# First attention: the second pass over wanted query columns only, in 10 chunks, and four heads of a 16-row tile in one maximum

## The chip, the cores and the metric

The kernel runs on all eight NeuronCores of one Trainium2 chip; cores 0 to 3 share one die, 4 to 7 the other. Each core works on its own share of the output, and no core waits for another. The metric is the device time in microseconds of the slowest core. A core has five engines with a program each: TensorE (PE, matmuls), VectorE (DVE), ScalarE (ACT), GpSimd (POOL) and SyncE (SP, which issues most DMAs). They wait for each other by semaphores only. TensorE writes to PSUM, eight banks of 512 float32 a partition.

## The reference, cut to what matters

Four images of 64 channels and 56 x 56 pixels go through a windowed attention, 32 text tokens are appended (N = 3168 rows an image), and then come an attention over all rows (the first attention, the one changed here), a mixture of six experts, a second attention and a mixture of eight. The first attention is:

```python
h, d = (HEADS, HEAD_DIM)            # 4 heads of 16
qkv = jnp.einsum('bnc,oc->bno', x, W_qkv) + b_qkv
q, k, v = (qkv[0], qkv[1], qkv[2])  # [B, h, N, d]
attn = jnp.einsum('bhnd,bhmd->bhnm', q, k) * SCALE
attn = jax.nn.softmax(attn, axis=-1)
out = jnp.einsum('bhnm,bhmd->bhnd', attn, v)
```

## The kernel before

**Stages.** `phase_a` is the windowed attention, `phase_t` the first attention (some 245 to 1018 us), `phase_f` the six experts, `phase_c` and `phase_d` the rest. `phase_t` holds keys and values of three images (three slots) and computes the rows of four lists of queries: 5, 5, 13 and 5 tiles of 128 columns (`TILES`), 28 tiles or 3584 columns. Lists 0 and 1 hold 528 wanted rows each, list 2 holds 1632 and list 3 again 528; the remaining columns are repeated rows that nobody needs. The last tile of lists 0, 1 and 3 (tiles 4, 9, 27) so has 16 wanted rows. List 3's keys and values are gathered by GpSimd into the slot that list 0 used (line 656), after the first two chunks.

**The key, value and query projections** come first. Queries of lists 0 and 1 are made among the key chunks. GpSimd gathers the rows of a list, one indirect DMA a tile (line 650), and raises `q_in[list]`. Those of lists 2 and 3 (six groups, `LATE`) are made later, in between first-pass items: at unit `late_unit(n) = 60 + 4 * n` TensorE transposes a group (`turn_queries`, line 698, which waits for all of its list's gathers) and projects the group before (`queries`, line 705).

**The first pass** finds for each query and head the maximum score. Its work is a list of *items*. For a tile there are 28 units (4 heads x 7 pieces of at most 454 keys): TensorE multiplies 128 queries by 454 keys into one of three PSUM banks (line 735, `RING = 3`), and VectorE takes the maximum (line 918). When a tile's units are done, VectorE makes the negated maximum in three bf16 parts by five small operations (lines 902 to 910), placed behind the next tile's first five units. A *row item* then turns it into rows by four small matmuls (line 741), and VectorE copies these under the queries, as three more contraction rows (line 927, "Qs"). The row item of tile t stands in the list ahead of unit 8 (`ROWS_AFTER`) of tile t + 1. There are 784 units and 28 row items, 812 items.

**The second pass** makes the exponentials and the product. A *chunk* is a run of query columns, 384 or 256 wide (`CHUNKED` counts its tiles), 11 chunks. For each of the 25 key tiles, a *step*: TensorE computes the scores of four heads with the maximum subtracted, in two pairs (line 751, banks 0 to 3), ScalarE takes the exponential of a pair into `prob` in SBUF (line 1031), and TensorE multiplies with the values of the step before, the four heads side by side on 32-column strips of the array in float32 (line 763, bank 4). After 25 steps ScalarE copies the chunk's result out (line 1036). So there are 275 steps.

**The order.** TensorE's order of scores, products and items is written out in one loop. Between the matmuls of a step it issues items up to `first + int(PACE * weight)`, where the weight is the number of tile columns of all steps so far; that is the pace at which the first pass runs ahead in the second. Before a chunk it must have issued every item up to the row item of the chunk's last tile, and it waits until VectorE has read them:

```python
ready = lambda c: at["rows", (CH_[c][2] + CH_[c][3]) // P - 1, 0] + 1
items_to(ready(0))
...
for c in range(nchunk):
    items_to(ready(c))
    pe.wait_ge(mu_free, ready(c))
```

With `CHUNKED` as it is, `first` is 95, item 95 being the first behind tile 2's row item.

Of the kernel before, what the change touches and what calls it, by code (L numbers as in the profile page):

```python
# [382 lines left out]
KU = 454  # L383
NU = -(-N // KU)
RING = 3
PACE = 1.19
ROWS_AFTER = 8
ROWS = 6 * D0
M0 = ROWS
# [18 lines left out]

SLOT = (2, 1, 0, None)
TILES = (5, 5, RT, 5)  # L410
CHUNKED = ((3, 2), (2, 3), (3, 3, 3, 2, 2), (3, 2))
QT = sum(TILES)
QA = QT * P
R0 = TILES[0] + TILES[1]
# [47 lines left out]
    sp.wait_ge(s["in"], 48)  # L462


def phase_t(nc, io, XH, hT, Ks, V, Qs, rows, G, consts, eps, later):

# [3 lines left out]
    with ExitStack() as ctx:  # L472
# [13 lines left out]
        kparts = upper[:, 3 * QA:3 * QA + 3 * N].rearrange("p (a n) -> p a n", a=3)  # L486
        wq, wk, wv, turn, ident, row_of, k_row_of, v_row_of = (consts[n] for n in CONSTS)
        identh = sb("identh", [P, P], BF16)

        sq = sb("sq", [P, 2, 3, C])  # L490
        rest = sb("rest", [P, 2, QC])
# [6 lines left out]
        nsp = sb("nsp", [P, 2, G0, 3], BF16)  # L498

        O = XH[:, 0:QA]  # L500
        prob = rows[:].rearrange("p t a c -> p (t a c)")[:, 0:2 * G0 * QC].rearrange("p (s h n) -> p s h n", s=2, h=G0)
        pb = ctx.enter_context(nc.psum_tensor("t_ps", [P, 8, 512], F32))
        FW, QTURN, QPROJ, KEY, BW, VAL = (0, 1), 2, 3, (4, 6), 5, 7

# [34 lines left out]

        AT = {g: s for g, s in zip(range(groups_to[1]), (per + 6, per + 7, 2 * per + 6, 2 * per + 7))}  # L540
        LATE = range(groups_to[1], n_qg)
        late_unit = lambda n: 60 + 4 * n


        CH_ = []
        for p in range(len(TILES)):
            t = sum(TILES[:p])
            s = SLOT[p] if SLOT[p] is not None else SLOT[0]
            for size in CHUNKED[p]:
                CH_.append((Ks[:, s], V[:, s], t * P, size * P))  # L550
                t += size
        nchunk = len(CH_)
        list_of = [p for p, n in enumerate(TILES) for _ in range(n)]


        UNITS = G0 * NU
        ITEMS = []
        for t in range(QT):
            for j in range(UNITS):
                if t and j == ROWS_AFTER:  # L560
                    ITEMS.append(("rows", t - 1, 0))
                ITEMS.append(("unit", t, j))
        ITEMS.append(("rows", QT - 1, 0))
# [12 lines left out]
        with nc.Block() as block:  # L576
            @block.sync
            def _(sp):
                def rows_to_dram(k):
                    flat = rows[:].rearrange("p t a c -> p t (a c)")  # L580
                    for half, (i, t0, t1) in enumerate(((HALF, 0, 3 * HALF), (per, 3 * HALF, NT - 1))):
                        sp.wait_ge(raw_ready, per * k + i)
                        sp.wait_ge(x_ready, per * k + i)
                        sp.dma_start(rows_of(k)[t0 * P:t1 * P, :].rearrange("(t q) c -> q t c", q=P), flat[:, t0:t1, :]).then_inc(
                            rows_out[half], 16)
                    sp.dma_start(rows_of(k)[t1 * P:N, :], flat[0:LAST, NT - 1, :]).then_inc(rows_out[1], 16)

                def keys_out(k):
                    for half, (i, c0, c1) in enumerate(((HALF, 0, HALF * QC), (per, HALF * QC, N))):
                        sp.wait_ge(p2_ready, per * k + i)  # L590
                        sp.dma_start(parts_of(k).rearrange("(a p) n -> p a n", a=3)[:, :, c0:c1], kparts[:, :, c0:c1]).then_inc(k_out[half], 16)

                def keys_stack(k):
                    for done in k_out:
                        sp.wait_ge(done, 16 * (k + 1))
                    src = parts_of(k).rearrange("(a h d) n -> a d h n", a=3, h=G0)
                    for r, pair in enumerate(PARTS):
                        sp.dma_start(Ks[r * D0:(r + 1) * D0, ORDER[k]], src[pair[1]]).then_inc(k_stacked[k], 16)

                def queries_out(p):  # L600
                    sp.wait_ge(q2_ready, groups_to[p])
                    cols = slice(col0[p], col0[p + 1])
                    sp.dma_start(q_parts[:, :, cols].rearrange("a p n -> p a n"), qparts[:, :, cols]).then_inc(q_out, 16)

                def queries_stack(p):
                    sp.wait_ge(q_out, 16 * (p + 1))
                    cols = slice(col0[p], col0[p + 1])
                    src = q_parts[:, :, cols].rearrange("a (h d) n -> a d h n", h=G0)
                    for r, pair in enumerate(PARTS):
                        sp.dma_start(Qs[r * D0:(r + 1) * D0, :, cols], src[pair[0]]).then_inc(q_stacked[p], 16)  # L610

                rows_to_dram(0)
                keys_out(0)
                keys_stack(0)
                rows_to_dram(1)
                queries_out(0)
                queries_stack(0)
                keys_out(1)
                keys_stack(1)
                rows_to_dram(2)  # L620
                queries_out(1)
                queries_stack(1)
                keys_out(2)
                keys_stack(2)

                sp.wait_ge(v_ready, n_ck)
                for n, s in enumerate(ORDER[1:]):
                    sp.dma_start(v_rows[n * P:(n + 1) * P, :], V[:, s].rearrange("p t h e -> p (t h e)")).then_inc(v_out, 16)
                for p in (2, 3):
                    queries_out(p)  # L630
                    queries_stack(p)

                sp.wait_ge(fw_done, n_ck)
                parts_gone(sp)
                for k, view in later.items():
                    sp.dma_start(view, io[k]).then_inc(later_in, 16)
                sp.wait_ge(later_in, 16 * len(later))
                rows_gone(sp, NS - 1)
                for done in k_stacked + q_stacked:
                    sp.wait_ge(done, SPREAD)  # L640
                sp.wait_ge(v_out, 32)

            @block.gpsimd
            def _(pool):
# [6 lines left out]
                            ap=row_of[:, t:t + 1], axis=0)).then_inc(q_in[p], 16)  # L651

                pool.wait_ge(v_out, 32)
                pool.wait_ge(pv_done, len(CHUNKED[0]) * NT)
                for h in range(G0):
                    pool.indirect_dma_start(Ks[0:ROWS, SLOT[0], h, :], None, k_parts[1], bass.IndirectOffsetOnAxis(
                        ap=k_row_of[:, h:h + 1], axis=0)).then_inc(kv_in, 16)
                pool.indirect_dma_start(V[:, SLOT[0]].rearrange("p t h e -> p (t h e)"), None, v_rows, bass.IndirectOffsetOnAxis(
                    ap=v_row_of[:, 0:1], axis=0)).then_inc(kv_in, 16)

            @block.tensor
            def _(pe):
# [58 lines left out]
                def item(n):  # L721
# [3 lines left out]
                    if kind == "unit":  # L725
                        p, h, k = list_of[t], j // NU, j % NU
                        k0, k1 = k * KU, min((k + 1) * KU, N)
                        if j == 0 and t * P == col0[p]:
# [3 lines left out]
                            else:  # L732
                                pe.wait_ge(k_stacked[ORDER.index(SLOT[p])], SPREAD)
                        K = Ks[:, SLOT[p] if SLOT[p] is not None else SLOT[0]]
                        pe.matmul(pb[:, bank, 0:k1 - k0], Qs[0:ROWS, h, t * P:(t + 1) * P], K[0:ROWS, h, k0:k1],  # L735
                                  start=True, stop=True).then_inc(mu_full, 1)
                    else:

                        pe.wait_ge(n_ready, t + 1)
                        for h in range(G0):  # L740
                            last = pe.matmul(pb[M0:M0 + 3, bank, h * P:(h + 1) * P], nsp[:, t % 2, h, :], identh[:], start=True, stop=True)
                        last.then_inc(mu_full, 1)

# [38 lines left out]
                        item(n)  # L782
                        n += 1

                ready = lambda c: at["rows", (CH_[c][2] + CH_[c][3]) // P - 1, 0] + 1
                items_to(ready(0))

                pe.wait_ge(x_ready, n_ck)
# [2 lines left out]
                for c in range(nchunk):  # L791

                    items_to(ready(c))
                    pe.wait_ge(mu_free, ready(c))
                    for s in range(NT):
                        weight += CH_[c][3] // P
                        end = first + int(PACE * weight)
                        for pair in range(2):
                            scores(c, s, pair)
                            items_to(min(n + 1, end))  # L800
                        if s:
                            product(c, s - 1)
                        items_to(end)
                    product(c, NT - 1)

            @block.vector
            def _(dve):
# [85 lines left out]
                def maxima_step(t, step):  # L893

                    if step:
                        dve.wait_ge(n_own, t * 4 + step)
                    else:
                        dve.wait_ge(mu_free, at["unit", t, UNITS - 1] + 1)
                        wait(dve, n_ready, t - 1)
                    a, b, parts = nm[:, t % 2, 0], nm[:, t % 2, 1], nsp[:, t % 2]  # L900
                    if step == 0:
                        dve.tensor_reduce(a, mx[:, t % 2], AX.X, ALU.min).then_inc(n_own, 1)
                    elif step == 1:
                        dve.tensor_copy(parts[:, :, 0], a).then_inc(n_own, 1)
                    elif step == 2:
# [6 lines left out]
                for n, (kind, t, j) in enumerate(ITEMS):  # L912
# [9 lines left out]
                    else:  # L922
                        if t == QT - 1:
                            for step in range(5):
                                maxima_step(t, step)
                        dve.wait_ge(mu_full, n + 1)
                        dve.tensor_copy(Qs[M0:M0 + 3, :, t * P:(t + 1) * P],
                                        pb[M0:M0 + 3, 5 + n % RING, :].rearrange("p (h n) -> p h n", h=G0)).then_inc(mu_free, 1)
                    for m in range(1, len(LATE) + 2):
                        if kind == "unit" and t * UNITS + j == late_unit(m):  # L930
                            if m >= 2:
# [1012 lines left out]
def build_program(shapes):  # L1944
# [3 lines left out]
    with ExitStack() as ctx:  # L1948
# [21 lines left out]
        with ExitStack() as attention:  # L1970
# [5 lines left out]
            consts["ident"] = ident  # L1976
            phase_a(nc, io, XH, hT, Ks, V, consts)
            Qs = part("Qs", [P, G0, QA], BF16)
            rows = part("rows", [P, NT, 2, C])
            phase_t(nc, io, XH, hT, Ks, V, Qs, rows, rows_G, consts, eps, later)  # L1980
        xqkv = keep("xqkv", [C + 1, XT * P])
        nmx_all = keep("nmx_all", [P, H1, RT * UT])
# [176 lines left out]
```

## Time and profile before

| | us |
|---|---|
| three runs | 1815.01, 1821.87, 1823.46 (median 1821.87) |
| the profiled execution, slowest core (core 5), first to last instruction | 1819.8 |
| core 0 in the same execution | 1779.1 |
| first attention's two passes on core 5, first item to last product | 400.6 to 1017.7 |

The page gives busy shares over the whole span; a busy TensorE is modelled from pipelined matmuls, so the timeline's starts are the safer thing to measure with. A timeline row has the start, the length, the engine, line and tiles, and "xN" for N instructions in a run; what stands in brackets is the idle time before it and who ended it.

### The profile page before, as it was taken

How to read it: one execution, taken by the hardware profiler on the slowest of the kernel's cores; microseconds unless marked ns; L12 is line 12 of the kernel's file. 1: busy time of each engine (PE TensorE's matmuls, PEld its weight loads, DVE VectorE, ACT ScalarE, POOL GpSimd, SP SyncE). 2: the span in 40 equal slices, each digit the busy share in tenths (PEclk: the TensorE clock that was granted, in tenths of full speed). 3: DMA queues.
4: the chain of work that ended last, by engine and by line, in shares of the span. 5: the costliest groups of instructions: out<-in, count | busy, mean ns of one | idle time of the engine just before them, and what ended most of it. 6: DMA issues, size and time to landing. Idle time of an engine off the chain costs nothing. (4 is left out here: it accounts for less than half of the span.)

```text
span 1819.8 us, 33869 instructions; the slowest of 8 cores (1779.1 to 1819.8 us)
## 1 busy us (share of the span) xinstructions
PE 1618.1 (89%) x10281; PEld 939.8 (52%) x10281; DVE 1297.5 (71%) x2317; ACT 1055.4 (58%) x2033; POOL 428.8 (24%) x344
## 2 busy tenths in 40 slices
PE   3888879996899999999999779937999999999968
PEld 3666656541233433333432545427788777887522
DVE  6999955466898899999880235415888888889834
ACT  3444444330466666666668323405999999999630
POOL 5666631112001000000000233151431343313111
PEclk9999975555699999999999877766999999999858
DMA  6000002787411100000000000010000000000000
GB/s 65 2 2 2 2 18 54 126 141 125 73 33 36 40 1 1 2 1 1 2 1 1 1 1 6 6 36 1 1 1 1 2 1 1 1 1 1 1 1 10
DMA packets 49310, 36.55 MB, mean 20 GB/s; under 512 B 32397, under 2 KB 44400, under 8 KB 49073
## 3 DMA queue, kind: packets, MB, share of 16 engines
q1 hardware_dynamic: 46466, 28.44, 9.1%
q0 software_dynamic: 2352, 5.93, 1.5%
q8 instruction: 93, 1.52, 0.3%
q14 instruction: 79, 0.65, 0.1%
q10 hardware_dynamic: 320, 0.00, 0.0%
HBM read 21.39 MB, written 12.98 MB: 19 GB/s over the span
## 5 line engine op out<-in xcount | busy, mean ns | idle before, releaser
L918 DVE TENSOR_REDUCE t_mx<-t_ps 128x1 f32<-128x454 f32 (+1 forms) x784 | 452.0, 623 | 68.6 <-PE t_ps L735 51.5
L1031 ACT ACTIVATE rows<-t_ps 128x768 f32<-128x768 f32 (+3 forms) x550 | 363.9, 711 | 153.3 <-PE t_ps L751 147.9
L1574 DVE TENSOR_REDUCE nmx_all<-c_ps 128x1 f32<-128x792 f32 (+1 forms) x416 | 382.9, 977 | 68.2 <-PE c_ps L1484 68.2
L1651 ACT ACTIVATE c_ps<-c_ps,nmx_all 128x792 f32<-128x792 f32 (+1 forms) x416 | 371.4, 904 | 37.2 <-DVE nmx_all L1574 32.9
L1484 PE MATMUL c_ps<-c_stackq,c_stackk 128*128 128x396 f32 (+1 forms) x1664 | 371.9, 361 | 7.5 <-DVE c_stackk L1563 5.1
L1484 PEld LDWEIGHTS c_ps<-c_stackq,c_stackk 128*128 128x128 f32 (+1 forms) x1664 | 277.2, 187 | 68.1 <-issue 60.2
L735 PE MATMUL t_ps<-Ks,Qs 96*128 96x454 bf16 (+1 forms) x784 | 283.3, 382 | 19.8 <-issue 9.3
L751 PE MATMUL t_ps<-Qs,Ks 99*128 99x384 bf16 (+3 forms) x1100 | 244.7, 305 | 8.0 <-ACT rows L1031 3.5
L763 PE MATMUL t_ps<-rows,V 128*17 128x384 f32 (+3 forms) x2200 | 207.5, 447 | 1.3 <-ACT rows L1031 1.3
L735 PEld LDWEIGHTS t_ps<-Ks,Qs 96*128 96x128 bf16 x784 | 70.9, 98 | 187.1 <-issue 170.7
L751 PEld LDWEIGHTS t_ps<-Qs,Ks 99*128 99x128 bf16 (+1 forms) x1100 | 95.7, 99 | 128.5 <-issue 78.1
L1376 POOL MEMSET f_rh<- 1x3584 f32 x1 | 3.1, 3076 | 429.4 <-POOLq L576 429.4
L1464 PE MATMUL c_ps<-xqkv,XH 65*128 65x136 f32 x576 | 95.9, 310 | 4.0 <-ACT xqkv L1630 4.0
L190 PE MATMUL a_p_vw<-a_w,a_vexp 128*128 128x128 f32 x588 | 78.6, 287 | 18.0 <-POOL a_vexp L316 18.0
L1464 PEld LDWEIGHTS c_ps<-xqkv,XH 65*128 65x128 f32 x576 | 81.5, 209 | 24.2 <-issue 23.6
L316 POOL TENSOR_TENSOR a_kexp<-a_kv,a_mask 128x896 f32<-128x896 f32 x42 | 71.8, 1709 | 75.8 <-DVE a_kv L261 75.6
L1651 ACT ACTIVATION_READ_ACCUMULATOR c_ps<-c_ps,nmx_all 128x1 f32 (+1 forms) x416 | 88.3, 212 | 0.0
L190 PEld LDWEIGHTS a_p_vw<-a_w,a_vexp 128*128 128x128 f32 x588 | 71.6, 198 | 28.4 <-issue 28.4
L763 PEld LDWEIGHTS t_ps<-rows,V 128*17 128x17 f32 (+1 forms) x2200 | 38.1, 95 | 78.3 <-issue 78.3
L316 POOL TENSOR_TENSOR a_vexp<-a_kv,a_mask 128x896 f32<-128x896 f32 x42 | 71.8, 1709 | 8.8 <-POOL a_kexp L316 8.5
L650 POOL DMA_INDIRECT G<-h_rows,row_of x28 | 27.0, 964 | 147.8 <-DMA h_rows<-rows 141.0
L278 DVE TENSOR_TENSOR a_prob<-a_prob,a_stat 128x256 f32<-128x256 f32 x42 | 56.9, 1355 | 4.6 <-DVE a_stat L277 0.5
(241 smaller groups left out, 1920.9 us busy)
## 6 DMA issues: line engine op xcount, KB each, us to landing
Ks<-k_parts SPq DMA_DIRECT2D x18, 396.0 KB, 13.4
h_rows<-rows SPq DMA_DIRECT2D x6, 768.0 KB, 4.9
XH<-in_x SPq DMA_DIRECT2D x3, 729.0 KB, 13.6
k_parts<-XH SPq DMA_DIRECT2D x3, 612.0 KB
k_parts<-XH SPq DMA_DIRECT2D x3, 576.0 KB
v_rows<-V SPq DMA_DIRECT2D x2, 850.0 KB, 20.7
Qs<-q_parts SPq DMA_DIRECT2D x18, 80.0 KB, 2.8
Qs<-q_parts SPq DMA_DIRECT2D x6, 208.0 KB, 7.5
```

What stands on the lines that cost most here:

```text
L190: last = pe.matmul(p_vw[:, w // 4, w % 4 * P:(w % 4 + 1) * P], vexp[:, g % 2, w, :, :].rearrange("p h k -> p (h k)"), w2[:].rearrange("p t ...
L278: dve.tensor_tensor(rows_of(g), rows_of(g), wide(2), ALU.mult).then_inc(p_ready, 1)
L316: pool.tensor_tensor(dst[:, g % 2], kv[:, g % 2, which, :].rearrange("p (w k) -> p w k", k=WT).unsqueeze(2).to_broadcast([P, HW, NH, WT]), ...
L735: pe.matmul(pb[:, bank, 0:k1 - k0], Qs[0:ROWS, h, t * P:(t + 1) * P], K[0:ROWS, h, k0:k1], start=True, stop=True).then_inc(mu_full, 1)
L751: last = pe.matmul(pb[0:m, h, 0:w], K[0:M0 + 3, h, s * P:s * P + m], Qs[0:M0 + 3, h, col:col + w], start=True, stop=True)
L763: last = pe.matmul(pb[32 * h:32 * h + D0 + 1, 4, 0:w], values[0:m, s, h, :], prob[0:m, s % 2, h, 0:w], start=(s == 0), stop=(s == NT - 1), ...
L918: dve.tensor_reduce(mx[:, t % 2, h, k:k + 1], pb[:, 5 + n % RING, 0:min(KU, N - k * KU)], AX.X, ALU.max, negate=True).then_inc(mu_free, 1)
L1031: act.activation(prob[0:m, s % 2, 2 * pair:2 * pair + 2, 0:w], pb[0:m, 2 * pair:2 * pair + 2, 0:w], ACT.Exp).then_inc(p_full, 1)
L1464: last = pe.matmul(pb[:, bank, part * PJ:(part + 1) * PJ], wh[:, G, part, :], xqkv[:, col:col + PJ], start=True, stop=True)
L1484: last = pe.matmul(pb[0:w, r + half, 0:KC], stackk[:, buf, t * P:t * P + w], rows[:, :, off(c):off(c) + CH], start=(q == 0), stop=(q == 1))
L1574: dve.tensor_reduce(nmx_all[0:w, G, n:n + 1], pb[0:w, r:r + 2, 0:KC], AX.XY, ALU.max, negate=True).then_inc(max_done, 1)
L1651: act.activation(block_of, block_of, ACT.Exp, bias=nmx_all[0:w, G, n:n + 1], accum_out=es_all[0:w, G, n:n + 1]).then_inc(exp_done, 1)
```

## The change

The second pass covers `WIDTHS` columns of each list, 528 or 1632, and not all columns of its tiles: 10 chunks, 3216 columns, 250 steps. A chunk may now begin or end inside a tile; `ready` rounds up. Tiles 4, 9 and 27 (`LEFT`) get 7 units, not 28: the 32 first query columns of each head go to 32 rows of the same PSUM bank, by four matmuls on four column strips, and one reduction finds the maxima of all four heads. There are 721 units and 749 items. The late queries start at unit 26. The pace is 1.2 (with the weight now in columns / 128). `prob` has buffers of its own width. GpSimd fills the uncovered columns of the output with 1.0.

```diff
-PACE = 1.19
+PACE = 1.2
-CHUNKED = ((3, 2), (2, 3), (3, 3, 3, 2, 2), (3, 2))
+WIDTHS = ((256, 272), (256, 272), (384, 416, 416, 416), (256, 272))
+WIDEST = 416
+LEFT = (4, 9, 27)
+LEFT_ROWS = 32
...
-        prob = rows[:].rearrange("p t a c -> p (t a c)")[:, 0:2 * G0 * QC].rearrange("p (s h n) -> p s h n", s=2, h=G0)
+        prob = rows_all[:, 0:2 * G0 * WIDEST].rearrange("p (s h n) -> p s h n", s=2, h=G0)
...
-        late_unit = lambda n: 60 + 4 * n
+        late_unit = lambda n: 26 + 4 * n
...
-            for size in CHUNKED[p]:
-                CH_.append((Ks[:, s], V[:, s], t * P, size * P))
-                t += size
+            at_col = t * P
+            for w in WIDTHS[p]:
+                CH_.append((Ks[:, s], V[:, s], at_col, w))
+                at_col += w
...
+        units_of = lambda t: NU if t in LEFT else UNITS
         for t in range(QT):
-            for j in range(UNITS):
-                if t and j == ROWS_AFTER:
+            for j in range(units_of(t)):
+                if t and j == min(ROWS_AFTER, units_of(t) - 1):
...
-                pool.wait_ge(pv_done, len(CHUNKED[0]) * NT)
+                pool.wait_ge(pv_done, len(WIDTHS[0]) * NT)
...
+                pool.wait_ge(o_read, 1)
+                for p in range(len(TILES)):
+                    pool.memset(O[:, col0[p] + sum(WIDTHS[p]):col0[p + 1]], 1.0)
...
+                        if t in LEFT:
+                            k0, k1 = j * KU, min((j + 1) * KU, N)
+                            for h in range(G0):
+                                last = pe.matmul(pb[LEFT_ROWS * h:LEFT_ROWS * (h + 1), bank, 0:k1 - k0],
+                                                 Qs[0:ROWS, h, t * P:t * P + LEFT_ROWS], K[0:ROWS, h, k0:k1],
+                                                 start=True, stop=True, tile_position=(0, LEFT_ROWS * h))
+                            last.then_inc(mu_full, 1)
+                            return
...
-                        for h in range(G0):
+                        for h in range(1 if t in LEFT else G0):
...
-                ready = lambda c: at["rows", (CH_[c][2] + CH_[c][3]) // P - 1, 0] + 1
+                ready = lambda c: at["rows", (CH_[c][2] + CH_[c][3] - 1) // P, 0] + 1
...
-                        weight += CH_[c][3] // P
-                        end = first + int(PACE * weight)
+                        weight += CH_[c][3]
+                        end = first + int(PACE * weight / P)
...
-                        dve.wait_ge(mu_free, at["unit", t, UNITS - 1] + 1)
+                        dve.wait_ge(mu_free, at["unit", t, units_of(t) - 1] + 1)
...
-                        dve.tensor_copy(Qs[M0:M0 + 3, :, t * P:(t + 1) * P],
-                                        pb[M0:M0 + 3, 5 + n % RING, :].rearrange("p (h n) -> p h n", h=G0)).then_inc(mu_free, 1)
+                        each = LEFT_ROWS if t in LEFT else P
+                        dve.tensor_copy(Qs[M0:M0 + 3, :, t * P:t * P + each],
+                                        pb[M0:M0 + 3, 5 + n % RING, 0:G0 * each].rearrange("p (h n) -> p h n", h=G0)).then_inc(mu_free, 1)
```

## Rows read from the trace of the kernel before

**Rows 1.** The page: busy time and share of each engine.

```profile
span 1819.8 us, 33869 instructions; the slowest of 8 cores (1779.1 to 1819.8 us)
PE 1618.1 (89%) x10281; PEld 939.8 (52%) x10281; DVE 1297.5 (71%) x2317; ACT 1055.4 (58%) x2033; POOL 428.8 (24%) x344
```

**Rows 2.** The view of the cores: span and mean clock.

```profile
die 0 (median of its cores): 1781.9 us, clock 0.875
die 1 (median of its cores): 1815.7 us, clock 0.867
```

**Rows 3.** Windows, core 5: stretch, length, busy (xinstructions) by engine, clock, DMA.

```profile
core 5: us, PE busy (x) PEld busy (x) DVE busy (x) ACT busy (x) POOL busy (x), PEclk, DMA share, GB/s
428.00:448.00 20.00, 18.86 (x40) 4.02 (x40) 19.83 (x42) 0.00 (x0) 0.00 (x0) 0.50 0.70 144
...
484.70:1017.70 533.00, 521.64 (x4087) 191.30 (x4085) 421.11 (x842) 367.68 (x561) 4.59 (x5) 0.99 0.06 14
...
627.20:683.50 56.30, 56.13 (x400) 20.16 (x399) 51.56 (x104) 38.34 (x53) 0.00 (x0) 1.00 0.01 2
```

**Rows 4.** Timeline of TensorE, core 5: products of three steps, 384 columns.

```profile
701.63 0.84 PE L763 MATMUL t_ps<-rows,V 128*17 128x384 f32 x8
...
703.74 0.84 PE L763 MATMUL t_ps<-rows,V 128*17 128x384 f32 x8
...
706.03 0.84 PE L763 MATMUL t_ps<-rows,V 128*17 128x384 f32 x8
```

**Rows 5.** The same for a step of 256 columns with two items.

```profile
551.12 0.63 PE L763 MATMUL t_ps<-rows,V 128*17 128x256 f32 x8
...
552.61 0.63 PE L763 MATMUL t_ps<-rows,V 128*17 128x256 f32 x8
```

**Rows 6.** The same for steps without items, 384 and 256 columns.

```profile
966.47 0.84 PE L763 MATMUL t_ps<-rows,V 128*17 128x384 f32 x8
...
969.91 0.84 PE L763 MATMUL t_ps<-rows,V 128*17 128x384 f32 x8
...
989.99 0.63 PE L763 MATMUL t_ps<-rows,V 128*17 128x256 f32 x8
...
992.58 0.63 PE L763 MATMUL t_ps<-rows,V 128*17 128x256 f32 x8
```

**Rows 7.** Timeline of VectorE, core 5, items alone.

```profile
435.24 0.70 DVE L927 CAST Qs<-t_ps 3x512 bf16<-3x512 f32 x1
435.97 11.52 DVE L918 TENSOR_REDUCE t_mx<-t_ps 128x1 f32<-128x454 f32 x21
```

**Rows 8.** Windows, core 5, at the second pass's start and behind its end.

```profile
482.60:490.20 7.60, 7.05 (x25) 2.12 (x26) 3.38 (x6) 4.42 (x5) 0.00 (x0) 0.52 0.96 128
490.20:543.00 52.80, 52.80 (x381) 18.81 (x379) 48.51 (x99) 35.32 (x47) 0.00 (x0) 1.00 0.22 51
...
1018.00:1032.00 14.00, 13.59 (x61) 13.24 (x62) 4.23 (x4) 0.10 (x1) 3.08 (x1) 0.54 0.00 1
```

**Rows 9.** Row gathers: list 2's thirteenth and landing, core 5; landing, core 0.

```profile
414.62 0.94 POOL L650 DMA_INDIRECT G<-h_rows,row_of  x1 [0.27 <-issue]
DMA to landing us min/median/max: 15.1/16.1/17.2
...
DMA to landing us min/median/max: 2.4/4.5/18.4
```

**Rows 10.** A window and TensorE's timeline before the second pass, core 5; last row core 0.

```profile
411.00:428.00 17.00, 3.32 (x7) 0.72 (x7) 4.66 (x8) 0.00 (x0) 8.48 (x9) 0.50 0.99 145
...
414.91 0.53 PE L735 MATMUL t_ps<-Ks,Qs 96*128 96x444 bf16 x1 [2.37 <-issue]
...
447.97 1.06 PE L698 MATMUL t_ps<-ident,G 128*64 128x128 f32 x4
...
482.55 0.80 PE L751 MATMUL t_ps<-Qs,Ks 99*128 99x384 bf16 x2 [1.10 <-DVE Qs L927]
...
398.59 15.54 PE L735 MATMUL t_ps<-Ks,Qs 96*128 96x454 bf16 x29 [0.52 <-DVE t_mx L918]
```

More of the change, by code:

```diff
@@ L462, in stack_parts, with phase_t @@
     sp.wait_ge(s["in"], 48)
-def phase_t(nc, io, XH, hT, Ks, V, Qs, rows, G, consts, eps, later):
+def phase_t(nc, io, XH, hT, Ks, V, Qs, rows_all, G, consts, eps, later):
     with ExitStack() as ctx:
@@ L488, in phase_t @@
         identh = sb("identh", [P, P], BF16)
+        rows = rows_all[:, 0:NT * 2 * C].rearrange("p (t a c) -> p t a c", t=NT, a=2)
         sq = sb("sq", [P, 2, 3, C])
@@ L579, in rows_to_dram @@
                 def rows_to_dram(k):
-                    flat = rows[:].rearrange("p t a c -> p t (a c)")
+                    flat = rows.rearrange("p t a c -> p t (a c)")
                     for half, (i, t0, t1) in enumerate(((HALF, 0, 3 * HALF), (per, 3 * HALF, NT - 1))):
@@ L897, in maxima_step @@
                     else:
-                        dve.wait_ge(mu_free, at["unit", t, UNITS - 1] + 1)
+                        dve.wait_ge(mu_free, at["unit", t, units_of(t) - 1] + 1)
                         wait(dve, n_ready, t - 1)
-                    a, b, parts = nm[:, t % 2, 0], nm[:, t % 2, 1], nsp[:, t % 2]
+                    lots = 1 if t in LEFT else G0
+                    a, b, parts = nm[:, t % 2, 0, 0:lots], nm[:, t % 2, 1, 0:lots], nsp[:, t % 2, 0:lots]
                     if step == 0:
-                        dve.tensor_reduce(a, mx[:, t % 2], AX.X, ALU.min).then_inc(n_own, 1)
+                        dve.tensor_reduce(a, mx[:, t % 2, 0:lots], AX.X, ALU.min).then_inc(n_own, 1)
                     elif step == 1:
@@ L1978, in build_program @@
             Qs = part("Qs", [P, G0, QA], BF16)
-            rows = part("rows", [P, NT, 2, C])
+            rows = part("rows", [P, 2 * G0 * WIDEST])
             phase_t(nc, io, XH, hT, Ks, V, Qs, rows, rows_G, consts, eps, later)
```

## The prediction

> **What bounds the kernel now.** I read the page first: TensorE is busy 89% of the span, VectorE 71%, ScalarE 58% [rows 1]. The cores come next: the four of die 1 are 34 us longer than those of die 0 by the medians, so the end is set on die 1, on core 5 [rows 1, 2]. The change touches only one stage, the first attention's two passes, which in the windows view runs on core 5 from 401 to 1017.7 us, 616 of 1819.8 us. In the part where both passes run, 484.7 to 1017.7 us, TensorE is busy 98% of the time, VectorE 79%, ScalarE 69%; inside a chunk of 384 columns they are at 99.7, 92 and 68% [rows 3]. So while items and second pass are mixed evenly, TensorE sets the time, with VectorE close behind. Before that, while TensorE has only first-pass items to do (428 to 448 us), VectorE is the full one (19.8 of 20 us) and TensorE's clock stands at half, 1.2 GHz [rows 3]. The reader should keep those two regimes apart: an item costs its TensorE time in one and its VectorE time in the other.
>
> **Prices.** A step (one key tile of one chunk) with three items takes 703.74 - 701.63 = 2.11 us, one with four 706.03 - 703.74 = 2.29 us, at 384 columns [rows 4]; at 256 columns one with two items takes 552.61 - 551.12 = 1.49 us [rows 5]. So an item in the mix costs 0.19 us, and the step itself 1.54 us at 384 and 1.11 at 256, a line of 0.0034 us a column: 1.16 at 272, 1.65 at 416. A step without items isn't bound by TensorE but by the turn through ScalarE: two of them take 969.91 - 966.47, 1.72 each at 384, and 992.58 - 989.99, 1.295 each at 256 [rows 6]; the line gives 1.35 at 272, 1.83 at 416. An item alone costs VectorE's pitch: 21 reductions in 11.52 us (0.54 us apart), and with the small operations on the minima and the copy of 0.70 us that belong to each tile, 0.56 an item [rows 7].
>
> These prices, checked on the kernel before: its 275 steps are 150 of 384 and 125 of 256 columns, 150 x 1.54 + 125 x 1.11 = 369.8; 717 items x 0.19 = 136.2; the 40 steps without items add 7.3; a chunk's end and start about 1.0, for eleven 11 (the chunk from 627.2 to 683.5 us takes 56.3, its 25 steps with 89 items sum to 55.4 [rows 3]). Together 524. The trace has 533 [rows 3]. The other 9 us are the start at half clock, the stretch of the second K gather, in which steps get long on die 1, and the last row item's wait; all three stay in the changed kernel, and cancel.
>
> **The change, part by part.** (1) Fewer columns. 250 steps instead of 275: 75 each of 256, 272 and 416 and 25 of 384, so 25 x 13.30 = 332.5 us of step time, 37 less.
> (2) Fewer items. 749 instead of 812, since a tile of 16 rows has 7 units and not 28. Its unit has four matmuls of 32 output rows on four column strips. No row of before shows a bf16 one of these. If they run side by side, as the product's eight records of 384 columns do in 0.77 us (four f32 streams in a row would need far more) [rows 4], a unit costs the 0.19 us of any item; one after the other it is 4 x 0.19 = 0.76, which for 21 units is 12 us more. The product's row is the nearest, so I take the first and keep 12 us as an upper bound. VectorE's work on a unit is the same.
> (3) The lead. This is where I part from a plain count. TensorE's order is written out: ahead of a chunk it must issue all items up to the row item of the chunk's last tile, and then wait for VectorE to have read them. Before, the first chunk starts at item 95 and the pace of 1.19 keeps ahead: the second list's chunks need 211 and 298 and find 243 and 303, the third's need 385, 472, 559, 617, 675 and find 392, 481, 571, 660, 719. Nowhere is TensorE made to catch up. After, the first chunk starts at item 66, two tiles, not three, and the pace of 1.2 keeps only the same lead while chunks get wider: a chunk of 416 columns at column 1664 ends in tile 16, four tiles ahead. Found and needed at the chunk starts are 126/132, 189/190, 249/256, 313/343, 403/459, 501/546, 598/633, and 696/691. That makes seven bursts of 6, 1, 7, 30, 56, 45 and 35 items, 180 in all, in which ScalarE has nothing to do and an item costs 0.56 us, not 0.19. After a burst the pace owes nothing, so 8, 14, 11 and 9 steps of the four wide chunks go without items, at ScalarE's rate.
> Sum of the second pass after: steps 332.5; 503 items in the mix (749 - 66 - 180) x 0.19 = 95.6; steps without items, the last chunk's 25 among them, over TensorE's own time 13.3; ten chunk ends 10; bursts 180 x 0.56 = 100.8, and 0.6 us for each to drain, 4.2. Together 556.4, that is 32 us more than before by the same prices. The even mix alone would have brought 47 us less; the bursts take back 79.
> (4) The clock in and after a burst. With items alone the clock stands at 0.50 all through 428 to 448 us, and once the second pass has begun it takes 7.6 us until it is at 1.00 (482.6 to 490.2); right behind the second pass's end it is at 0.54 [rows 3, 8]. A burst is as thin a load as 428 to 448 us, and four of them last 17 to 31 us. If the clock falls, about 8 us of steps of 416 columns run at half rate: some 3.0 us each (2 x 1.65 less the fixed 0.26) against 1.83, 3 us lost a burst, 12 for the four. If it doesn't fall, nothing. I take 12.
> The Trainium skill, TensorE: Matmul & The Clock Gate, section on the clock gate, states that half rate is the state of rest and that only dense matmul work releases it, with idle gaps bringing it back; by that rule the sum holds the 12 us, without it 0. The trace agrees where it can, at the two ends of the second pass [rows 8].
> (5) The start. The first chunk can go when 66 items are issued, not 95, which is 29 x 0.56 = 16 us sooner. But the late queries move with it, from unit 60 to unit 26, and the first of these transposes waits for the 13 gathers of list 2. On core 5 GpSimd issues the thirteenth at 414.6 us, and they take 16 us to land, so it is there at about 430.7 [rows 9]. Unit 26 comes at about 428.4 us, as this die's TensorE starts only seven units between 411 and 428, with gaps like the one of 2.37 us that no semaphore ends [rows 10]. The wait is 1 to 2 us there. From the transpose to the first scores it is 482.55 - 447.97 = 34.6 us for 34 items before [rows 10]; after, 40 items, 3 us more. So the first scores come at 430 + 34.6 + 3 = 467.6, 15 us sooner. On core 0 there are no such gaps (29 items from 398.6 to 414.1 us), unit 26 would come at about 411 [rows 10], and gathers take up to 18.4 us to land [rows 9]; there most of the gain may be lost, but core 0 is the shortest, with 40 us to spare [rows 1].
> (6) The rest. GpSimd's fill of the unwanted columns stands behind the K gather, of which nothing waits but list 4, and this engine has no work in the second half of the stage: nothing, and some 0.1 us if that cover went. SyncE's stores of the late queries come sooner than needed. The probabilities' buffer only changes shape. The pace of 1.2 for 1.19 is in the counts. Everything behind 1017.7 us is the same work and moves as one.
>
> Sum against the profiled execution: + 32 + 12 - 15 = + 29 us, 1819.8 to 1849. The median of the runs shown is 2 us above that span: 1851 us.
>
> **Rivals.** A: the bursts cost only what the items cost in the mix (VectorE catching up beside ScalarE's steps). Then the second pass is 47 us shorter, the start 15, and the time 1821.9 - 62 = 1760. It speaks for it that VectorE has 8% to spare in a chunk [rows 3]; against it, that the second pass's matmuls stand behind the burst in TensorE's own order, so ScalarE can't be fed. A burst's item costs some 0.44 us over the mix (79 / 180), so with the clock's 12 us the sign turns under about 115 items in bursts; there are 180. This is the side other than my forecast. B: the clock doesn't fall in bursts: 1839. C: the four small matmuls run one after the other: 1863. D: the die's gaps before the first chunk grow with the earlier transposes and the 15 us don't come: 1866. E: bursts are cheaper than their VectorE price by half (ScalarE still working off the last chunk, clock at full): 32 + 12 falls to about zero, 1815 to 1830.
>
> **How the numbers follow.** Forecast 55% (its own range 1840 to 1860), B 14%, C 10%, D 6%, E 7%, A 8%. What a measurement can tell from no change is 0.5%, 9 us, so A is faster (8%), E the same (7%), the others slower (85%). The range goes from within E's upper end, 1826, to past D, 1868; A and half of E are left out.
>
> **What would show it.** ScalarE's exponentials must show seven holes at chunk starts, the long ones of about 17, 31, 25 and 20 us in front of the four wide chunks, with VectorE full and TensorE two thirds busy in them. Behind each the clock should be at 0.5 for some microseconds. Steps of 416 columns should take 1.83 us without and 2.4 with four items. First scores on core 5 at about 468 us. The four matmuls of a small unit should start together. The prediction is wrong if the four holes are not there or are under 10 us each, or if the stage's end on core 5 comes before 1018 us.

## The result, and the profile after

| | us |
|---|---|
| before, median of 4 runs | 1819.89 (1815.01 to 1823.46) |
| after, median of 4 runs | 1857.76 (1857.57 to 1858.49) |
| ratio | 1.0207, 95% interval 1.0191 to 1.0223 |
| profiled execution, slowest core | before 1819.8 (core 5), after 1855.7 (core 3) |

The change makes the kernel 2.1% slower; 1851 us was forecast. In some executions the cores of one die are granted a lower clock throughout and the time is some per cent longer; every ratio in this document leaves these out, the medians beside the ratios do not. The view of the cores of the kernel after (span and mean granted clock):

```profile
core 3: 1855.7 us, clock 0.838
core 5: 1827.4 us, clock 0.843
die 0 (median of its cores): 1851.0 us, clock 0.840
die 1 (median of its cores): 1828.5 us, clock 0.843
```

Against [rows 2] the dies have changed places: die 1 was the longer by 34 us, now it is die 0, by 22. In each of the eleven profiles of this case one die takes 9 to 18 us longer than the other behind the stage, by the means of their cores, and in most it also reaches its second pass later (by 12 us in the profile of before) or spends up to 7 us more in it. Which die it is goes with the chip that ran the kernel: of the timed executions of the kernel before, die 0 was the longer in all seven on chip 2 and in all seven on chip 5, die 1 in ten of eleven on chip 12. Those on one chip were made together, so the chip and the occasion aren't told apart. I call the other die the quiet one, and compare the slowest core with the slowest, and beside it a quiet core with a quiet one (core 0 of before, core 5 of after).

Windows over the second pass, from the first scores to the last copy, columns as in [rows 3]; core 0 of before, core 5 of after:

```profile
465.00:994.80 529.80, 520.01 (x4092) 192.03 (x4092) 421.50 (x843) 368.75 (x561) 4.60 (x5) 0.99 0.06 14
```
```profile
462.40:1041.90 579.50, 545.14 (x3815) 179.71 (x3815) 399.16 (x814) 333.87 (x510) 5.11 (x9) 0.89 0.05 12
```

TensorE, VectorE and ScalarE have fewer instructions, the last two less busy time too (399 for 422 us, 334 for 369), and the stretch is 49.7 us longer; the clock's mean fell from 0.99 to 0.89. The slowest cores say the same: 535.1 us before, 584.7 after, + 49.6. In front of it their first scores came 11.5 us sooner (482.6, now 471.1), behind it 2.2 us were saved: + 36 us in the profiled executions, + 38 by the medians.

Where it went, in ScalarE's timeline of core 3 after (rows as in the timelines ahead):

```profile
515.23 0.38 ACT L1056 ACTIVATE XH<-t_ps 128x256 f32<-128x256 f32 x1 [1.14 <-PE t_ps L781]
519.62 1.14 ACT L1051 ACTIVATE rows<-t_ps 128x544 f32<-128x544 f32 x2 [4.01 <-PE t_ps L769]
...
615.22 1.14 ACT L1051 ACTIVATE rows<-t_ps 128x544 f32<-128x544 f32 x2 [4.70 <-PE t_ps L769]
...
657.97 0.40 ACT L1056 ACTIVATE XH<-t_ps 128x272 f32<-128x272 f32 x1 [0.98 <-PE t_ps L781]
676.25 1.51 ACT L1051 ACTIVATE rows<-t_ps 128x768 f32<-128x768 f32 x2 [17.88 <-PE t_ps L769]
...
763.14 1.62 ACT L1051 ACTIVATE rows<-t_ps 128x832 f32<-128x832 f32 x2 [32.35 <-PE t_ps L769]
...
843.89 1.62 ACT L1051 ACTIVATE rows<-t_ps 128x832 f32<-128x832 f32 x2 [26.58 <-PE t_ps L769]
...
921.09 1.62 ACT L1051 ACTIVATE rows<-t_ps 128x832 f32<-128x832 f32 x2 [20.94 <-PE t_ps L769]
```

L1056 is the copy of a chunk's result, L1051 the exponentials. The bracket is ScalarE's idle time: between the copy and the next chunk's first exponential it waits 4.0, 4.7, 17.9, 32.4, 26.6 and 20.9 us, for 6, 7, 30, 56, 45 and 35 items. These are the six larger of the seven bursts, 106.5 us in all. What the others do in the longest, windows of core 3:

```profile
730.30:762.50 32.20, 28.34 (x64) 6.15 (x63) 31.46 (x67) 0.49 (x1) 0.00 (x0) 0.55 0.00 1
763.00:771.00 8.00, 7.36 (x39) 1.36 (x36) 0.00 (x0) 6.04 (x8) 0.00 (x0) 0.69 0.00 0
```

VectorE is busy 31.5 of 32.2 us, ScalarE 0.5, and the clock is at half for most of it (mean 0.55); it isn't back at once when the chunk begins (0.69 over the next 8 us). In the holes of 4.0 and 4.7 us the mean is still 0.90, and the fall shows in the steps behind; core 3, behind the first hole and behind that of 17.9 us:

```profile
519.60:524.60 5.00, 4.59 (x27) 1.17 (x25) 0.63 (x1) 3.44 (x6) 0.00 (x0) 0.50 0.00 0
676.20:682.00 5.80, 5.39 (x22) 1.01 (x24) 0.00 (x0) 4.06 (x6) 0.00 (x0) 0.50 0.00 0
```

The end of the longest hole as a step sees it, products in core 5's timeline of TensorE:

```profile
751.94 1.59 PE L781 MATMUL t_ps<-rows,V 128*17 128x416 f32 x8
753.47 1.18 PE L769 MATMUL t_ps<-Qs,Ks 99*128 99x416 bf16 x4
754.58 0.89 PE L781 MATMUL t_ps<-rows,V 128*17 128x416 f32 x8
...
771.22 0.89 PE L781 MATMUL t_ps<-rows,V 128*17 128x416 f32 x8
772.85 0.89 PE L781 MATMUL t_ps<-rows,V 128*17 128x416 f32 x8
774.88 0.89 PE L781 MATMUL t_ps<-rows,V 128*17 128x416 f32 x8
```

The first product of the chunk takes 1.59 us at half clock, the next 0.89, and from one to the other it is 2.64 us. Steps of 416 columns without items then take 1.63 and 2.03 us in turn, 1.83 on average, as the line through [rows 6] gave.

### The profile page after: what moved, and what is told of

Same layout as the page of the kernel before. It is cut to its first block and busy times, and to the rows that moved or that the text cites. A ratio compares the mean times of both kernels' runs of the same rounds, so it can differ in the third digit from the quotient of the medians.

```text
span 1855.7 us, 32862 instructions; the slowest of 8 cores (1826.0 to 1855.7 us)
## 1 busy us (share of the span) xinstructions
PE 1629.3 (88%) x9972; PEld 929.2 (50%) x9972; DVE 1259.1 (68%) x2254; ACT 1020.2 (55%) x1982; POOL 429.0 (23%) x348
## 5 line engine op out<-in xcount | busy, mean ns | idle before, releaser
L937 DVE TENSOR_REDUCE t_mx<-t_ps 128x1 f32<-128x454 f32 (+1 forms) x721 | 414.6, 622 | 166.2 <-PE t_ps L753 143.8
L1051 ACT ACTIVATE rows<-t_ps 128x512 f32<-128x512 f32 (+5 forms) x500 | 328.4, 704 | 239.4 <-PE t_ps L769 232.5
L753 PE MATMUL t_ps<-Ks,Qs 96*128 96x454 bf16 (+1 forms) x700 | 274.8, 410 | 26.6 <-DVE t_mx L937 19.8
L769 PE MATMUL t_ps<-Qs,Ks 99*128 99x256 bf16 (+5 forms) x1000 | 227.7, 317 | 22.6 <-ACT rows L1051 11.6
L781 PE MATMUL t_ps<-rows,V 128*17 128x256 f32 (+5 forms) x2000 | 192.5, 457 | 0.8 <-ACT rows L1051 0.8
L769 PEld LDWEIGHTS t_ps<-Qs,Ks 99*128 99x128 bf16 (+1 forms) x1000 | 83.6, 101 | 165.2 <-issue 131.4
L753 PEld LDWEIGHTS t_ps<-Ks,Qs 96*128 96x128 bf16 x700 | 65.9, 100 | 192.6 <-issue 182.7
```

The lines of the kernel that those rows point to most:

```text
L769: last = pe.matmul(pb[0:m, h, 0:w], K[0:M0 + 3, h, s * P:s * P + m], Qs[0:M0 + 3, h, col:col + w], start=True, stop=True)
L781: last = pe.matmul(pb[32 * h:32 * h + D0 + 1, 4, 0:w], values[0:m, s, h, :], prob[0:m, s % 2, h, 0:w], start=(s == 0), stop=(s == NT - 1), ...
L937: dve.tensor_reduce(mx[:, t % 2, h, k:k + 1], pb[:, 5 + n % RING, 0:min(KU, N - k * KU)], AX.X, ALU.max, negate=True).then_inc(mu_free, 1)
L1051: act.activation(prob[0:m, s % 2, 2 * pair:2 * pair + 2, 0:w], pb[0:m, 2 * pair:2 * pair + 2, 0:w], ACT.Exp).then_inc(p_full, 1)
```

## The experiments

All compared with the kernel before on the same chip: pace14, no_left, dense and left_only on chip 2, hull_no_left on chip 5, the other four on chip 12. First four, on where the time is.

**pace14.** The pace alone, so that nothing is owed at any chunk start.

```diff
-PACE = 1.2
+PACE = 1.4
```

> The changed kernel with a pace of 1.4 and nothing else. No chunk start then asks for items that are not issued yet: the bursts of 6, 1, 7, 30, 56, 45 and 35 items are gone. Theory (bursts at VectorE's price, and the clock they cost): the second pass goes from 578 us to about 499 + 5, the time from 1858 to 1780 to 1790, faster than before by some 35 us, and the clock stays at 1.00 from about 475 us to the last chunk. Rival 1 (the wide chunks' steps themselves are what is slow): no change, 1858. Rival 2 (the late queries at unit 26 cost the time, in front of the second pass): no change either.

Measured: 1783.25 us, ratio 0.9798 (0.9781 to 0.9815). The 2.1% loss has become a 2.0% gain by one constant. Core 5's second pass takes 505.8 us:

```profile
466.30:972.10 505.80, 490.04 (x3815) 175.88 (x3815) 396.48 (x814) 333.86 (x510) 5.11 (x9) 0.99 0.06 14
```

The instructions are the same 3815 of TensorE as in 462.40:1041.90 above, and ScalarE's busy time is the same; the stretch is 74 us shorter, and the clock is at 0.99 again. Both rivals fall.

**no_left.** 28 units for the small tiles again, in the changed kernel.

```diff
-LEFT = (4, 9, 27)
+LEFT = ()
```

> The changed kernel with 28 units for tiles 4, 9 and 27 again (the same columns, pace and lead), 63 items more. Theory: at chunk starts 525 items are now owed, not 180 (27, 22, 49, 72, 98, 87, 77, 37, 56), so the time rises by 345 x 0.56 less what the steps without items give back, by the same prices + 164 us, to about 2020. Rival (an item costs about the same wherever it stands): 63 items at 0.19 to 0.62 us, 1870 to 1897.

Measured: 2010.08 us, ratio 1.1049 (1.1023 to 1.1076), 152 us over the changed kernel, where the prices gave 164 and the rival 12 to 39. The second pass alone takes 740 to 743 us on all cores, 163 more than on the quiet die of the changed kernel. The hole ahead of the first chunk of 416 columns, with 98 items owed (98 x 0.56 = 55), in ScalarE's timeline of core 5:

```profile
781.18 0.49 ACT L1056 ACTIVATE XH<-t_ps 128x384 f32<-128x384 f32 x1 [1.27 <-PE t_ps L781]
837.97 1.62 ACT L1051 ACTIVATE rows<-t_ps 128x832 f32<-128x832 f32 x2 [56.30 <-PE t_ps L769]
```

So the small tiles, which take few items, saved this kernel from worse, and the mistake is the lead, not they.

**dense.** Two more matmuls behind each item of a burst, their result unused.

```diff
-                    items_to(ready(c))
+                    while n < ready(c):
+                        items_to(n + 1)
+                        for bank in range(2):
+                            pe.matmul(pb[:, bank, 0:384], Qs[0:ROWS, 0, 0:P], Ks[0:ROWS, SLOT[1], 0, 0:384], start=True, stop=True)
```

> The changed kernel; behind each item of a burst stand two matmuls of 384 columns whose result nobody reads (banks 0 and 1), so that TensorE streams 0.5 us of every 0.56 and the burst lasts as long as before. Theory with the clock as a cost of its own: the clock stays at 1.00 through the bursts and the steps behind them run at full rate, which gives back 2 to 3 us at each of six chunk starts: 1858 - 15 = 1843 (1838 to 1850). Rival (the clock costs nothing, the steps behind a burst wait for ScalarE anyway): 1858 or a little more.

Measured: 1845.98 us, ratio 1.0146 (1.0119 to 1.0174), 12 us under the changed kernel. The longest burst, core 0:

```profile
724.60:756.00 31.40, 30.49 (x172) 13.72 (x170) 31.20 (x66) 0.15 (x1) 0.00 (x0) 1.00 0.00 1
```

It lasts as long as before and the clock stays at 1.00. Some stretches at half clock are left elsewhere (0.92 over 715 to 760 us on core 5). On the quiet dies the second pass takes 567.6 to 572.1 us where the changed kernel takes 577.2 to 579.9, 9 us less. The clock is a cost of its own, of 9 to 12 us; adding work to the engine that waits made the kernel faster.

**left_only.** The small tiles in the kernel before, all columns and its own lead and pace kept.

```diff
+LEFT = (4, 9, 27)
+LEFT_ROWS = 32
...
+        units_of = lambda t: NU if t in LEFT else UNITS
```

> The kernel before with the 7-unit tiles 4, 9 and 27 alone: 749 items, 275 steps over all 3584 columns, first chunk at item 95, pace 1.19, so no bursts. (The 96 unneeded columns of those tiles get no maximum subtracted; nothing that is wanted changes.) Theory (in the mix an item costs its TensorE time of 0.19 us and a step without items falls to ScalarE's rate): 8 us less than before, 1812. Rival (an item removed gives VectorE's 0.56 us): 35 us less, 1785.

Measured: 1820.45 us, ratio 0.9999 (0.9977 to 1.0021). The rival's 35 us are out, but the 8 us aren't there either; on the quiet die (4 to 7) the second pass takes 524.1 to 527.2 us against 529.6 to 531.2 on the quiet die before, 4 to 5 less. What is missing is in the small units. TensorE, core 5 of the changed kernel, two small units (L748) between pairs of scores; below, the same place of before with plain units:

```profile
500.88 0.39 PE L769 MATMUL t_ps<-Qs,Ks 99*128 99x256 bf16 x2
501.20 0.38 PE L748 MATMUL t_ps<-Ks,Qs 96*32 96x454 bf16 x4
501.51 0.39 PE L769 MATMUL t_ps<-Qs,Ks 99*128 99x256 bf16 x2
501.83 0.38 PE L748 MATMUL t_ps<-Ks,Qs 96*32 96x454 bf16 x4
```
```profile
550.20 0.38 PE L751 MATMUL t_ps<-Qs,Ks 99*128 99x256 bf16 x2
550.43 0.35 PE L735 MATMUL t_ps<-Ks,Qs 96*128 96x454 bf16 x1
550.62 0.38 PE L751 MATMUL t_ps<-Qs,Ks 99*128 99x256 bf16 x2
```

The four run together, 0.38 us from the first's start to the last's end, about as long as one plain unit (0.35). Rival C, one after the other, falls. But a pair of scores and a unit take 501.51 - 500.88 = 0.63 us, with a plain unit 550.62 - 550.20 = 0.42. A small unit so costs 0.2 us more than a plain one, 4 us for 21. Which part of it is slow no run here separates. The trace has one lead: the weight load of a plain unit starts 0.11 us ahead of its matmul (550.32 and 550.43 us), the four loads of a small unit start with their matmuls (501.20).

Next four, on what stays of the start and of the distribution.

**lead95.** The lead of the kernel before, pace 1.3.

```diff
-PACE = 1.2
+PACE = 1.3
-        late_unit = lambda n: 26 + 4 * n
+        late_unit = lambda n: 60 + 4 * n
...
-                items_to(ready(0))
+                items_to(95)
```

> The changed kernel with the lead of the kernel before: first chunk at item 95, late queries from unit 60, pace 1.3, no bursts. By the same prices the second pass takes as long as pace14's (500 against 499). Theory (the earlier start is worth nothing on a quiet die, where the gathers are waited for instead, and 10 to 16 us only on the die that starts late): first scores at 465 to 469 us on the quiet die and 476 to 484 on the other, and the time 1783 + 10 = 1793 (1788 to 1799). Rival (29 items less in front are worth 16 us on every core): quiet die at 478 to 485 too, and 1799 or more; second rival (nothing on either die): 1783.

Measured: 1781.34 us, ratio 0.9773 (0.9706 to 0.984). First scores come at 462.7 to 468.3 us on die 0 and 474.0 to 480.7 on die 1, within 3 us of the theory; in pace14 they come at 462.3 to 471.1 on all cores. So starting at item 66 gives nothing on the quiet die and some 10 us on the late one. The time missed (1793 was expected, not under 1788): I had the second pass as long as pace14's, and it takes 490.5 to 493.2 us on the quiet die and 492.2 to 497.0 on the other, where pace14 takes 505.4 to 506.4 and 508.4 to 511.7. So the later start is paid back by some 14 us in the pass, and the time comes out at the second rival's 1783 without its mechanism. In pace14 and here a middle stretch, core 5:

```profile
745.00:785.00 40.00, 38.79 (x252) 13.27 (x245) 37.95 (x77) 23.77 (x30) 0.00 (x0) 1.00 0.00 1
```
```profile
745.00:785.00 40.00, 39.47 (x263) 13.15 (x262) 37.75 (x79) 26.20 (x33) 0.00 (x0) 1.00 0.00 1
```

VectorE is busy 95% in the first and 94% in the second; more items a step make the steps longer (the second chunk of 416 columns takes 68.4 us at 1.4, 64.1 at 1.3), and pace14's pace is above what is needed.

**pace14_late38.** The late queries from unit 38.

```diff
-PACE = 1.2
+PACE = 1.4
-        late_unit = lambda n: 26 + 4 * n
+        late_unit = lambda n: 38 + 4 * n
```

> Pace 1.4 as in pace14, and the late queries from unit 38, not 26. In pace14 TensorE comes to the first late transpose at unit 26 and waits there for list 2's gathers (first scores at 462 to 471 us on all cores). Theory: with twelve more units ahead of it the wait is filled with work that is done anyway, and the first scores come up to 12 x 0.56 = 6.7 us sooner; on a die with long gaps between 411 and 428 us less. Time 1783 - 5 = 1778 (1775 to 1781). Rival (the start is bound by the late queries' own chain of 26 us, wherever it stands): 1783.

Measured: 1778.47 us, ratio 0.9761 (0.972 to 0.9802). The first scores come at 452.7 to 458.6 us on the quiet die, where pace14's has 465.2 to 471.1, and at 459.9 to 465.1 on the other. The wait for the gathers is as long as 7.29 us even so, in TensorE's timeline of core 0:

```profile
424.69 1.03 PE L708 MATMUL t_ps<-ident,G 128*64 128x128 f32 x4 [7.29 <-DMA G<-h_rows,row_of]
```

The median over the eight cores of the first scores' start is 459.3 us, in pace14 466.7: 7 us sooner, where up to 6.7 were forecast. The time's gain of 5 us lies inside the two intervals, so the time alone doesn't show it.

**hull.** The number of items issued follows the flattest line that stays above every chunk's need.

```diff
-                first = n
+                points, done = [(0, n)], 0
+                for c in range(nchunk - 1):
+                    done += NT * CH_[c][3]
+                    points.append((done, ready(c + 1)))
+                goal, k = [points[0]], 0
+                while k < len(points) - 1:
+                    k = max(range(k + 1, len(points)), key=lambda j: ((points[j][1] - goal[-1][1]) / (points[j][0] - goal[-1][0]), j))
+                    goal.append(points[k])
...
-                        end = first + int(PACE * weight / P)
+                        end = issued(weight)
```

> The changed kernel, where the number of items issued follows the flattest rising line that is never below what the next chunk needs (66 at the start, 459 at the first chunk of 416 columns, 633 at the third, 749 at the last chunk; a pace of 1.40, 1.07 and 0.88) in place of one pace. No bursts, and the only steps without items are the last chunk's 25. Theory (a step without items costs ScalarE's floor of 1.83 us where TensorE alone would need 1.65, and then the items crowd elsewhere up to VectorE's limit): second pass 482 + 5 against pace14's 504, time 1783 - 17 = 1766 (1760 to 1772). Rival (beyond the bursts the distribution doesn't matter): 1783.

Measured: 1762.25 us, ratio 0.9671 (0.9631 to 0.971), 57 us under the runs of the kernel before beside it (1818.83), and 95 under the changed kernel's median. The second pass takes 485.3 to 489.3 us on the quiet die:

```profile
462.00:947.30 485.30, 477.05 (x3815) 178.28 (x3815) 400.55 (x814) 333.42 (x510) 5.11 (x9) 0.99 0.06 15
600.00:640.00 40.00, 39.90 (x349) 16.69 (x346) 38.93 (x79) 26.52 (x47) 0.00 (x0) 1.00 0.01 2
745.00:785.00 40.00, 39.70 (x271) 13.60 (x269) 34.42 (x70) 28.11 (x36) 0.00 (x0) 1.00 0.01 1
```

At 600 us TensorE and VectorE are both full (39.9 and 38.9 of 40), at 745 VectorE has 14% to spare. The rival, that beyond the bursts the distribution doesn't matter, falls.

**hull_late38.** Both.

> Both: the line of hull and the late queries from unit 38. If the two gains add, 1766 - 5 = 1761 (1755 to 1768), 3.2% under the kernel before; if the earlier start is eaten by a first chunk that waits for items, 1766.

Measured: 1762.53 us, ratio 0.9681 (0.9634 to 0.9727): nothing over hull. The first scores do come sooner, by 8 us in the median of the eight cores, and the medians of the profile's dies are lower (1729 and 1747 us for 1743 and 1756), but the timed runs don't show it; the two gains didn't add within what six runs can tell.

**hull_no_left.** The fewer columns alone, without bursts.

```diff
-LEFT = (4, 9, 27)
+LEFT = ()
```

> The kernel of hull with 28 units for tiles 4, 9 and 27 again: the fewer columns alone, without bursts (a pace of 1.74 in the first chunk, 1.50, 1.07, 1.04 behind it). With hull's own order TensorE has left its place to VectorE in the first five chunks (0.60 us an item, chunk times 43.9 to 61.9 us for 75 to 104 items). Theory: there an item removed is worth VectorE's price, and the 63 items of the small tiles, which were worth 6 us on a quiet die in left_only, are worth some 29 us here: second pass 519 us, time 1762 + 29 = 1791 (1785 to 1797), still 28 us under the kernel before. Rival (0.19 us an item, as in left_only): 1762 + 10 = 1772.

Measured: 1779, 1790, 1835 and 1856 us, too far apart for a ratio, so the expected 1791 is neither shown nor refuted by the time. I read the profile, with a span of 1777.2 us. On the quiet die (4 to 7) the second pass takes 505.2 to 508.9 us, some 20 more than hull's 485.3 to 489.3. The first two chunks on a quiet core each, in this kernel (core 4) and in hull (core 1):

```profile
471.80:523.60 51.80, 50.66 (x396) 21.18 (x396) 48.85 (x102) 29.21 (x52) 0.00 (x0) 0.93 0.28 61
523.60:570.70 47.10, 46.03 (x388) 19.63 (x389) 45.81 (x93) 28.83 (x51) 0.00 (x0) 1.00 0.01 1
```
```profile
462.00:508.30 46.30, 45.52 (x400) 18.81 (x401) 40.80 (x85) 29.23 (x52) 0.00 (x0) 0.92 0.30 68
508.30:552.20 43.90, 43.72 (x382) 18.46 (x380) 42.90 (x86) 28.78 (x52) 0.00 (x0) 1.00 0.01 2
```

In the first chunk 17 items more cost 5.5 us, 0.32 each, in the second 5 cost 3.2, 0.64. Over the first five chunks it is 42 items and 16.4 us, 0.39 each, over the last five, in which VectorE has room, 21 items and 3.4 us, 0.16 each. So the price moves between TensorE's 0.19 and VectorE's 0.60 with the place of the item, and the 20 us for all 63 lie between the theory's 29 and the rival's 10: both missed.

## Why the prediction came out as it did

The direction and the mechanism held, and the time came out near the forecast (1851 for 1857.76); the movement was + 29 by the sum and + 38 by the medians. Three terms were off, two of them in size and one in its make-up, and they did not all pull the same way.

**The lead (3).** Held. The holes are where they were written down, 17.9, 32.4, 26.6 and 20.9 us for a forecast of 17, 31, 25 and 20, and a chunk's duration is near its sum: on core 5 after, the chunk of 384 columns with the burst behind it takes 86.8 us, where 51.3 + 1 + 56 x 0.56 + 0.6 gives 84.3. pace14 shows that it is the bursts, and no_left that the price of 0.56 us an item holds up to 98 items.

**The clock (4).** The fall came, and 12 us stand against 9 to 12 measured by dense, but the size is luck: two errors cancel. I had 3 us for each of four long bursts. It falls behind the two of 6 and 7 items too, where the holes are 4.0 and 4.7 us (in the window 513 to 523 us on core 0 after the mean clock is 0.66), and 9 to 12 us over six bursts are 1.5 to 2 each: the clock is at half for 5 to 6 us of steps and not 8, and the step at half clock takes 2.64 us and not 3.0. The Trainium skill, TensorE: Matmul & The Clock Gate, section on the clock gate, states that half rate is the state of rest and dense matmul work releases it; dense agrees, with 1.00 through the longest burst where the changed kernel has 0.55, and 12 us less time.

**Small tiles (2).** The matmuls run side by side, as I took it, but the price of 0.19 us a unit was too low: between scores it is about 0.4, and the 21 units cost 4 us more than the sum has.

**The start (5).** Held in kind, not quite in size: 11.5 us on the slowest core, for 15. The slowest core is of the other die than in the forecast, and it had the same gaps; TensorE's timeline of core 3 after:

```profile
412.50:432.00 19.50, 3.28 (x7) 0.63 (x6) 4.77 (x8) 0.00 (x0) 8.57 (x10) 0.50 0.99 138
```
```profile
423.95 0.54 PE L753 MATMUL t_ps<-Ks,Qs 96*128 96x454 bf16 x1 [2.38 <-DVE t_mx L937]
432.26 1.03 PE L708 MATMUL t_ps<-ident,G 128*64 128x128 f32 x4 [7.76 <-DMA G<-h_rows,row_of]
```

Seven units in 19.5 us, as in [rows 10], and then a wait of 7.8 us for the gathers where I had 1 to 2: the units ahead of the transpose were issued by 424.5 us, 4 sooner than I reckoned, and the gathers landed later, at 432.3 for 430.7. That the quiet die may lose most of the gain was forecast, for the right reason: its cores wait 13.6 to 16.8 us for the gathers and come to their first scores at 462.4 to 466.4 us, where lead95's quiet die, with 29 items more ahead of it, has 462.7 to 468.3.

**What the sum lacked.** Second pass + 49.7 us on quiet cores, against 32 + 12 = 44. 4 of the 6 us are the small units; what the other 2 are was not separated. The start gave 11.5 for 15, which adds 3.5, and 2.2 us were saved behind the stage, where the forecast had nothing: 29 + 5.6 + 3.5 - 2.2 gives the 36 of the profiled executions. That 1851 is as near as 7 us owes something to this last term and to the two errors in the clock's.

**The rivals.** A (bursts at the price of the mix) is refuted by no_left; its time, 1760, is what hull reaches by having no bursts at all. B (no fall of the clock) would have been 1839; dense, which comes near to that, has 1846. C is refuted by the four matmuls in 0.38 us, E by the holes at their full price (32.35 us for 56 items); E's time of 1815 to 1830 doesn't follow from its condition either, since 50 us off the bursts, no fall of the clock and the 15 us of the start would give some 1789, a faster kernel, and so its 7% belonged with A's on the side of faster and not with the same. D (the 15 us don't come) is out on the slowest core, though it describes the quiet die.

**Open.** What makes the gaps of 2.4 us in TensorE's first pass around 411 to 428 us, on one die at a time, and the 9 to 18 us behind the stage on the same die. They coincide with DMA activity of 0.99 in the windows, but core 0 before has 1.04 there without them. No run here took that load away. Why it is one die on one chip and the other on another is open too.

## What to carry to other kernels

When one engine's order is written out and a second one must be ahead of it, the lead is a budget that has to be checked at every boundary: widening the later pieces raises the need while the pace still covers only the average. List the items owed at each start before a run, and price them by the engine that serves them, not by the one that issues them. And once nothing is owed, spread the rest as flatly as the needs allow: the same work in the same kernel took 580, 506 and 485 us in the second pass.

## What the runs showed of the hardware

The granted clock fell to half in the four long bursts, where TensorE issued one matmul of 454 columns every 0.54 us (mean 0.55 in the longest), and right behind the holes of 4.0 and 4.7 us, and it was still at 0.50 over 5 us of steps behind the hole of 4.0 us and over 5.8 us behind that of 17.9. Matmuls whose result nobody reads kept it at 1.00 in the longest burst and gained 12 us here. Four matmuls of 32 columns run side by side in the time of one (0.38 us for 0.35), but a group of four between full-width matmuls costs 0.2 us more than a single full one. The late die isn't a fixed one: it was die 1 in the profile of before and die 0 in that of after, and in the timed executions of the kernel before it was die 0 on two chips and die 1, ten times of eleven, on a third.
